# Attention over neighbouring images and four sweeps: three PSUM banks in turn for the transposed scores and two for the row scores, in place of two and three

**Profiler page.** The page is one execution under the profiler, slowest core; times in us unless marked ns, Lnnn a source line. Parts: engine busy times, 40 slices in busy tenths (PEclk is TensorE's granted clock), DMA queues, the critical chain, the costliest instruction groups (busy, mean ns, idle before and its releaser), DMA issues.

```text
span 420.6 us, 12902 instructions; the slowest of 8 cores (413.2 to 420.6 us)
## 1 busy us (share of the span) xinstructions
PE 388.7 (92%) x5418; PEld 308.9 (73%) x5418; DVE 297.1 (71%) x856; ACT 151.4 (36%) x313; POOL 194.6 (46%) x169
## 2 busy tenths in 40 slices
PE   8956748999999999999999997899999989999997
PEld 4644735776777776767776663799999989999996
DVE  3966552877987877878888665566666666677665
ACT  1860243764665765656645575700000000000000
POOL 8300062687678998959959521022211111114432
PEclk9995697999999999999999999999999999999999
DMA  7899894422423522321300000400000000000112
GB/s 179 226 233 189 197 242 117 126 57 72 126 56 74 126 49 54 102 66 38 101 2 2 2 3 0 171 2 4 4 3 4 3 2 4 3 3 2 44 47 80
DMA packets 16122, 29.64 MB, mean 70 GB/s; under 512 B 2064, under 2 KB 11488, under 8 KB 15936
## 3 DMA queue, kind: packets, MB, share of 16 engines
q1 hardware_dynamic: 15648, 28.71, 26.4%
q10 hardware_dynamic: 416, 0.11, 0.1%
HBM read 18.35 MB, written 10.35 MB: 68 GB/s over the span
## 4 chain that ended last, share of the span: by engine, by line
PE 78%; DVE 9%; DMA 6%; issue 3%; ACT 2%; SPq 1%; ACTq 0%; DVEq 0%
PE ps_t L1071 14%; PE ps_t L968 11%; PE ps_m L1071 11%; PE ps_o L988 11%; PE ps_o L1071 10%; PE ps_m L895 9%; DMA parts_of_k_and_q<-parts 4%; DVE row_max L726 4%; PE ps_o L920 3%; PE ps_o L927 2%; PE ps_o L1002 2%; DMA kstack<-parts_of_k_and_q 2%; ACT probs L610 1%; PE ps_m L968 1%; DVE recip L774 1%
## 5 line engine op out<-in xcount | busy, mean ns | idle before, releaser
L726 DVE TENSOR_REDUCE row_max<-ps_m 128x1 f32<-128x512 f32 x208 | 122.4, 637 | 51.1 <-PE ps_m L895 50.9
L610 ACT ACTIVATE probs<-ps_t 128x512 f32<-128x512 f32 x177 | 96.6, 596 | 61.3 <-PE ps_t L968 59.4
L475 POOL TENSOR_TENSOR sums<-probs 128x1024 f32<-128x1024 f32 x26 | 61.8, 2376 | 82.2 <-ACT probs L610 82.2
L895 PE MATMUL ps_m<-kstack,qstack 96*128 96x256 f32 x384 | 84.6, 306 | 10.2 <-DMA kstack<-parts_of_k_and_q 8.4
L475 POOL TENSOR_TENSOR sums<-sums,probs 128x1024 f32<-128x1024 f32 x36 | 85.5, 2375 | 9.1 <-ACT probs L610 5.0
L968 PE MATMUL ps_t<-qstack,kstack 98*128 98x256 f32 x354 | 79.9, 309 | 8.1 <-issue 6.6
L968 PEld LDWEIGHTS ps_t<-qstack,kstack 98*128 98x128 f32 x354 | 54.9, 191 | 28.3 <-issue 20.1
L895 PEld LDWEIGHTS ps_m<-kstack,qstack 96*128 96x128 f32 x384 | 63.0, 199 | 15.3 <-issue 9.6
L563 POOL COPY state<-before 128x104 f32<-128x104 f32 x44 | 12.1, 274 | 106.6 <-DVE before L859 106.6
L988 PE MATMUL ps_o<-probs,v 128*32 128x256 f32 x768 | 52.6, 391 | 0.0
L1071 PE MATMUL ps_o<-before,w_pairs 128*64 128x91 f32 x960 | 47.7, 241 | 0.0
(11 more groups left out here) (131 smaller groups left out, 438.8 us busy)
## 6 DMA issues: line engine op xcount, KB each, us to landing
parts_of_k_and_q<-parts SPq DMA_DIRECT2D x33, 256.0 KB, 4.4
kstack<-parts_of_k_and_q SPq DMA_DIRECT2D x20, 256.0 KB, 4.8
qstack<-parts_of_k_and_q SPq DMA_DIRECT2D x13, 256.0 KB, 5.3
kstack<-parts_of_k_and_q SPq DMA_DIRECT2D x20, 128.0 KB, 5.7
x_all<-x_dram SPq DMA_DIRECT2D x4, 512.0 KB, 8.6
w_later<-sweep_dram SPq DMA_DIRECT2D x1, 1728.0 KB, 8.1
qstack<-parts_of_k_and_q SPq DMA_DIRECT2D x13, 128.0 KB, 3.5
out_dram<-out_cols SPq DMA_DIRECT2D x3, 416.0 KB, 2.4
```

What stands on the lines that cost most here:

```text
L475: engine.tensor_tensor(sums[:, place, :], first, probs[:, tile % P_RING, :], ALU.add).then_inc(s_add[adder], 1)
L610: nc.scalar.activation(probs[:, n % P_RING, 512 * half:512 * half + 512], score_bank(2 * n + half)[0][:, :], ACT.Exp, scale=SCALE).then_in ...
L726: vec.tensor_reduce(row_max[:, p % 2, w, half:half + 1], ps_m[m % M_RING][:, 0:n * L], AX.X, ALU.max).then_inc(s_mr, 1)
L895: last = mm(ps_m[m % M_RING][:, L * k:L * k + L], qstack[0:PARTS, p % Q_RING, h, 128 * qt:128 * qt + 128], kstack[0:PARTS, PLACE[j], h, :] ...
```

**Old kernel.**

- time, median of 3 runs: 423.12 us (422.49 to 434.62)
- profiled execution, its own time: 422.4 us
- span of its slowest core (core 6): 420.6 us
- spans of the 8 cores: 413.2 to 420.6 us
- busy, share of the span: PE 92%, PEld 73%, DVE 71%, ACT 36%, POOL 46%
- 80 to 220 us: PE busy of each 20 us: 19.3 to 19.8 us, granted clock 1.00
- 80 to 220 us: DVE busy of each 20 us: 15.2 to 17.4 us
- one row maximum, mean (VectorE): 637 ns
- one exponential of 128x512, mean (ScalarE): 596 ns
- one reciprocal of 128x128, mean (VectorE): 946 ns, two for each query

**Computes.**

```python
# layer 0: x = x + attention(groupnorm(x)); 26 images of a sample, each attends to its 3 or 4 neighbours
q = xt @ wq.T + bq                                   # xt: (B, T, L = 256, C = 128)
kv = xt[:, idx].reshape(B, T, Kn * L, c)             # keys and values of the neighbours
k = kv @ wk.T + bk
v = kv @ wv.T + bv
scores = einsum('btqhd,btkhd->bthqk', qh, kh) / sqrt(dh)      # 4 heads, dh = 32
attn = softmax(scores + key_bias, axis=-1)
out = einsum('bthqk,btkhd->btqhd', attn, vh).reshape(B, T, L, c) @ w_out.T + b_out
# layer 1: x = x + sweeps(groupnorm(x)); four directions, each of 15 steps
new = cur + relu(conv1d(prev, w))                    # 9 taps, along lines of 16 positions
```

**Change tried.** The eight banks are shared out anew: three `ps_t` and two `ps_m`. A row score now waits for the maximum two row scores back (before, three), a transposed score for the exponential three back (before, two). The last scores, once all row maxima are made, still go round all five banks. The small averages of the normalisation tables move to the third `ps_t` bank, and the wait for the tables moves from the third row score (`m == M_RING - 1`) to the first transposed score.

```diff
-P_RING, S_RING, Q_RING, G_RING, PARTS_RING, M_RING = 6, 2, 4, 4, 8, 3
+P_RING, S_RING, Q_RING, G_RING, PARTS_RING, T_RING, M_RING = 6, 2, 4, 4, 8, 3, 2
...
-        ps_t = [ctx.enter_context(nc.psum_tensor(f"ps_t{i}", [128, 512], F32)) for i in range(2)]
+        ps_t = [ctx.enter_context(nc.psum_tensor(f"ps_t{i}", [128, 512], F32)) for i in range(T_RING)]
...
-            return ps_k if which >= Y_TABLE else ps_m[M_RING - 1]
+            return ps_k if which >= Y_TABLE else ps_t[T_RING - 1]
...
-                return (ps_t + ps_m[0:2])[j]
+                return (ps_t[0:2] + ps_m)[j]
...
             if m < LAST_SCORES:
-                return ps_t[m % 2], m - 1
-
-            return (ps_m + ps_t)[(m - LAST_SCORES) % (M_RING + 2)], m - M_RING - 1 if m >= LAST_SCORES + M_RING else 0
+                return ps_t[m % T_RING], m - T_RING + 1
+
+            turned = ps_t[LAST_SCORES % T_RING:] + ps_t[:LAST_SCORES % T_RING]
+            return (ps_m + turned)[(m - LAST_SCORES) % (M_RING + T_RING)], m - M_RING - T_RING + 1 if m >= LAST_SCORES + M_RING else 0
...
-                if m == M_RING - 1:
-
-                    pe.wait_ge(s_norm, len(TABLES))
                 at_least(pe, s_mr, m - M_RING + 1)
...
                         pe.wait_ge(s_lo, EARLY - 1)
+                        pe.wait_ge(s_norm, len(TABLES))
```

**After the run.** The edit cost 2.2% of the run time.

| | before | changed |
|---|---|---|
| time, median of 4 runs | 423.47 us | 432.48 us |
| range | 422.49 to 434.62 us | 431.51 to 434.01 us |
| profiled execution, its own time | 422.4 us | 432.7 us |
| span of its slowest core | 420.6 us | 430.9 us |
| spans of the 8 cores | 413.2 to 420.6 us | 424.4 to 430.9 us |

The ratio of the times is 1.0216, 95% interval 1.0188 to 1.0243: slower by about 9 us. The interval reaches to both sides of 1.02, so that it is slower is clear, and whether by more than 2% is not. (The 434.62 us among the four of before is a disturbed run, and the ratio leaves it out.)

The account below looks back on a forecast made before the run. The prediction took TensorE, in fixed program order, to bound the kernel from about 60 to 230 us. Eleven queries at 1.2 us lose 13 us, less 1 to 2 us gain: 11 to 12 us, so 434.5 us (427 to 443).

Parts of the forecast that it names:

- nothing given back in the last scores and the sweeps: After the attention: last-phase scores keep five banks in turn and sweeps keep theirs, so no time is regained there.
- The eleven queries that it counted: Queries whose row scores run beside other work, each some 15.6 us long: 11 x 1.2 = 13 us lost.
- The one wait that was priced in detail: Row score at 107.11 us waits about 1 us for a row maximum in place of 0.38 us: net 0.6 us.
- two waits behind the reciprocals: Elsewhere in a query's period, reciprocals of 0.95 us delay VectorE, making row scores wait twice, 0.4 to 0.6 us each.
- a loss of 1.2 us a query: Row-score waits in each query of some 15.6 us, overlapping waits counted once: about 1.2 us net.
- a gain of 1 to 2 us from the third transposed bank: Transposed scores: fewer TensorE waits for exponentials, 0.7 us in all between 75 and 215 us; 1 to 2 us allowed.
- The reverse case that the forecast named: Stalls fall where TensorE waits anyway, or VectorE catches up: 0.4 us a query, near 427 us; within 2%, chance 0.27.

**Why the prediction was right in direction and size, and which terms were off.**

| stretch from first to last reciprocal, us | maxima 637 ns | maxima halved |
|---|---|---|
| transposed 2, row 3 (before) | 167.7 | 164.8 |
| transposed 3, row 2 (the change) | 176.4 | 162.5 |
| transposed 2, row 2 | 176.4 | 166.0 |

- **The main cause: TensorE waits for VectorE's row maxima, as it has one bank less to run ahead in.** Forecast was 434.5 us (427 to 443), slower by over 2% with 0.7; measured were 432.48 us, 9.0 us more than before, ratio 1.0216 (1.0188 to 1.0243): slower for certain, over 2% not for certain. With only the third row-score bank gone, and the transposed scores left at two, the stretch is the same 176.4 us as in the full change. With each maximum cut from 637 to 396 ns the changed kernel took 417.61 us, the loss and more gone; two row-score banks in place of three then cost 1.2 us of stretch. That run keeps the moved averages and the moved wait for the tables, so these are not the cause. The row maxima were 15.5% of the chain of waits between 85 and 235 us in the changed kernel, 7.1% before, 0.9% with halved maxima; but 8.5% with two banks for each, at the same loss, so this share by itself measures nothing.
- **The place of the loss.** The forecast put it into the attention, with nothing given back in the last scores and the sweeps. Of the 10.3 us between the two profiled spans 8.7 us lie between the first and the last reciprocal, 0.4 us behind. The eleven queries that it counted are ten periods in that stretch and one that lies mostly ahead of it, whose last 10 us lost 0.5 us. The last scores, in five banks, lost and gave back nothing.
- **The one wait that was priced in detail was priced well.** Where adding the input to the output and making the low parts of the next keys delay VectorE, the forecast expected 0.6 us net. In the traces the way from the first two row scores after the key projection to the fifth row score behind them is 109.16 - 104.39 = 4.77 us before and 112.38 - 107.01 = 5.37 us after: 0.6 us. The score that was to wait about 1 us came 107.11 - 104.39 = 2.72 us into this way before and 110.76 - 107.01 = 3.75 us after: 1.03 us later. Only the wait is split in two there, as the row score two ahead of it already waited for its own bank.
- **The step that was mis-sized: two waits behind the reciprocals at 0.4 to 0.6 us each, thus a loss of 1.2 us a query.** With the 0.6 us above, these come to 1.4 to 1.8 us; the forecast made 1.2 us of them for waits that overlap, without a price for the overlap. The ten periods lose 8.7 us, 0.87 us each. The reciprocals' share, from the runs with short ones in both kernels, is 3.1 us in all, 0.31 us a query, in place of the 0.8 to 1.2 us of the two waits or the 0.6 us that the 1.2 us leave for them (with 0.20 of 0.95 us left of each reciprocal, so it may be a little more). All the rest is 5.6 us, 0.56 us a query. The timeline suggests the reason, which no run tested. The two reciprocals stand in the same 5.6 us of unbroken VectorE work in both kernels (before: 113.35 to 118.96 us). TensorE multiplies values in that time (1.07 us in every second slot) and makes the product that transposes the maxima, and neither needs a row-score bank; so the waits that two banks bring are partly filled by work that was there anyway. Row by row, from the first to the eighth row score of that part, 117.00 - 111.43 = 5.57 us became 120.72 - 114.66 = 6.06 us: 0.49 us for everything there.
- **The other term that was off: a gain of 1 to 2 us from the third transposed bank.** It gave 0.0 us: 176.4 us with it and without it. TensorE did stop waiting for exponentials (0.7 us to none between 75 and 215 us), but it runs its scores in one fixed order, and what it no longer lost ahead of a transposed score it lost ahead of a row score, whose maximum didn't come any sooner: with two banks for each, its matmuls waited 0.7 us for exponentials and 1.7 us for maxima, with the third transposed bank none and 2.9 us. The gain is real where VectorE is not late: with halved maxima the third transposed bank took 3.5 us off, more than those waits account for.
- **The two misses partly cancel.** The forecast sum was 13 us less 1 to 2 us, 11 to 12 us; the measured one is 8.7 us in the stretch and 0.5 us just ahead of it, less nothing. So the loss was put some 4 us too high and the gain 1 to 2 us too high, and the time came out nearer than the loss term by itself: that part is luck. The 9.0 us between the medians hold the scatter of the start as well: the cores of one execution reach their first reciprocal 6 to 7.4 us apart.
- The reverse case that the forecast named, a loss of 0.4 us a query and an end near 427 us, did not come. The overlap with the products of values is there, but the loss is 0.87 us a query, in place of the 1.2 us of the sum.

The same waits come back in each period of a query, on the engine that should be saturated. The Trainium skill says of such gaps, in "Perfetto Trace Analysis", section "Optimization Strategy", that they "can mean there isn't enough SBUF/PSUM for the next tile to be allocated". This case's runs agree: with one PSUM bank less for the row scores the stretch grew by 8.7 us.

**What to carry to other kernels.**

Count the banks of a turn against the worst lateness of the engine that empties them, not against its mean load: VectorE was only 82% busy in the kernel before (122.6 of the 150 us from 85 to 235 us), yet two banks lost 8.7 us, as its other work comes in lumps of 0.4 to 1.4 us between the maxima. When one engine feeds two turns in a fixed order, a bank is worth something only on the side that is late. The same bank was worth 0 us on the transposed side as long as the row side was late, and 3.5 us once it was not. And measure such a change between two landmarks in an engine's order rather than by the whole time: here that agreed to 0.1 us between the eight cores of an execution, where the whole runs of the changed kernel lie 2.5 us apart.

**What the hardware showed that I had not expected.**

Cutting a row maximum from 512 to 256 columns took the median of one from 680 to 424 ns, 256 ns less, so the 38% of its time that went away was enough to turn a loss of 8.7 us of stretch into a gain of 5.2 us against the kernel before. The Trainium skill, "VectorE: DVE Perf Modes", has `tensor_reduce` in 1x mode only ("The perf-mode tier table"), which it draws as one result a cycle ("Mode 1× (REGULAR) — the baseline"), and a clock of 0.96 GHz ("Specifications"). The estimate from those is 267 ns for 256 columns, and the trace's 256 ns agree within 4%.
